# Two blocks of attention and experts in one kernel: the second half's gates get room of their own, the steps stand in another order, and PE gets more filler matmuls

## The chip, the cores and the metric

The program runs on one core of a Trainium2 chip. The metric is the time of one execution on the device in microseconds; lower is better.

## The reference

Input `x` is (4, 256, 128): 4 batches of 256 tokens of width 128. Four residual steps follow each other, all in float32:

```
x = x + attention0(layernorm(x), ctx)       # 16 heads of 8, 64 context rows, tau and delta on the scores
x = x + ffn0(layernorm(x))
x = x + attention1(layernorm(x), ctx)
x = x + ffn1(layernorm(x))

# ffn0(x): x + shared(x) + sum over the top 2 of 16 experts of weight * down(silu(x @ wg) * (x @ wu))
# ffn1(x): 8 experts that each choose 65 of a batch's 256 tokens:
scores   = softmax(x @ router_w.T)                  # (b, s, e)
gate, id = top_k(scores transposed, 65)             # (b, e, 65)
y        = gelu(x[id] @ w1 + b1) @ w2 + b2
out      = zeros.at[id].add(y * gate)
```

## The kernel before, in words

Each engine has one program, written out as a tuple of steps `(step, arguments)`; the last number or numbers of a step are the PSUM banks that it uses (there are 8). An engine takes its steps strictly in this order and waits on semaphores inside them. So the order is a table, one per engine; only the queue of SyncE is written as loops.

The batches are treated one by one in the attentions and in `ffn0`, and in `ffn1` in two halves f = 0, 1 of two batches each. A batch has two tiles of 128 tokens.

Attention of layer l and batch b: `stats` (VectorE, mean and variance), `root` (GpSimd, four small steps, 1/sqrt), `normalise` (ScalarE), `turn_x` (PE transposes x), `xnT_copy`, `project_q`, `q_copy`, `scores` (PE, four banks), `score_max` (VectorE, the row maxima), `turn_max`, `scores_T` and `less_max` (PE, the transposed scores with the maxima taken off), `exp` (ScalarE, into `probs`, one buffer for even batches and one for odd), `values`, `turn_values`, `normalise_att` (VectorE), `turn_att`, `project_out`, `residual` (VectorE, into `xs`). `project_v` leaves the values in one bank until VectorE's `v_prep` has read them.

`ffn0`: `gate`, `route` (top 2), `turn_weights`; SyncE stores the weights to DRAM and loads them broadcast; `up0` 0 to 35 (nine per batch), `tanh0`, `gate_up0`, `weigh0` (GpSimd), `down0`.

`ffn1`, per half f: `router`, `router_softmax`, `router_exp`, `router_scores`, `turn_scores`, then on VectorE `choose_first`, seven `choose_round` and `choose_end`, which find the 65 largest of each row by eights and leave in `slot` the slot number of each chosen token. `score_copy` makes the scores ready for SyncE, which stores them to DRAM and loads them back in twelve broadcasts to 104 partitions, then does the same with `slot`. `gate_slots` (VectorE, five steps of 104 x 512) multiplies the scores by "this slot is mine" and so makes `gatedT`, the matrix that adds an expert's rows back to its tokens. Meanwhile PE turns the slots (`turn_slots`), VectorE makes one-hot matrices of them (`make_onehot`, four steps), PE gathers tokens by these (`gather`), runs `up1` and `down1` of the 8 experts and turns the result (`turn_y`), VectorE and ScalarE copy it to `y` (`y_copy`, `y_copy_last`), and `scatter` multiplies `gatedT` and `y` into the output banks; `finish` adds x and SyncE stores.

`gatedT` of both halves is one place, `gated_wide`. So SyncE loads the second half's scores there only when the first half's scatters are over: `sp.wait_ge(batch_done, BH * f)`. The slots follow in the same queue. `keep_warm(n, bank)` is n matmuls of zeros that nobody reads.

## Time and profile before

| what | us |
|---|---|
| runs | 191.5, 193.01, 193.01 |
| median | 193.01 |
| profiled execution, its own time | 194.31 |
| its span in the profile | 192.5 |
| PE busy | 168.6 (88%) |
| VectorE busy | 121.7 (63%) |
| ScalarE busy | 102.0 (53%) |
| GpSimd busy | 69.4 (36%) |

The busy shares are means over stages. The engines are PE (TensorE matmul), PEld (its weight loads), DVE (VectorE), ACT (ScalarE), POOL (GpSimd), and SPq the queue of SyncE. In a row of the timeline, square brackets at the end hold how long the engine was idle before and who released it; a row can hold several instructions of one kind (x8). An fp32 matmul of the program stands there as two.

### The profile page before, as it was taken

How to read it: one execution, taken by the hardware profiler on the slowest of the kernel's cores; microseconds unless marked ns; L12 is line 12 of the kernel's file. 1: busy time of each engine (PE TensorE's matmuls, PEld its weight loads, DVE VectorE, ACT ScalarE, POOL GpSimd, SP SyncE). 2: the span in 40 equal slices, each digit the busy share in tenths (PEclk: the TensorE clock that was granted, in tenths of full speed). 3: DMA queues.
4: the chain of work that ended last, by engine and by line, in shares of the span. 5: the costliest groups of instructions: out<-in, count | busy, mean ns of one | idle time of the engine just before them, and what ended most of it. 6: DMA issues, size and time to landing. Idle time of an engine off the chain costs nothing.

```text
span 192.5 us, 4167 instructions
## 1 busy us (share of the span) xinstructions
PE 168.6 (88%) x1434; PEld 135.6 (70%) x1434; DVE 121.7 (63%) x364; ACT 102.0 (53%) x271; POOL 69.4 (36%) x154
## 2 busy tenths in 40 slices
PE   7877797899999999999999885689599989999590
PEld 2554466577898878687699643369599978999590
DVE  4779487268997579596663799968316986002700
ACT  3494754784651435647436535558577932858100
POOL 4988000620598667466369611005302020000000
PEclk9999999999999999999999999999859999999969
DMA  5999300000536345200000043022000002513001
GB/s 152 349 444 419 143 5 0 0 7 3 163 96 167 104 139 159 63 0 3 0 2 3 3 106 116 5 64 55 0 0 3 3 0 56 169 51 118 0 0 58
DMA packets 12615, 15.54 MB, mean 81 GB/s; under 512 B 1713, under 2 KB 11825, under 8 KB 12338
## 3 DMA queue, kind: packets, MB, share of 16 engines
q1 hardware_dynamic: 12160, 14.88, 23.9%
q10 hardware_dynamic: 434, 0.38, 0.6%
q8 instruction: 12, 0.20, 0.4%
q14 instruction: 9, 0.07, 0.1%
HBM read 14.62 MB, written 0.64 MB: 79 GB/s over the span
## 4 chain that ended last, share of the span: by engine, by line
PE 48%; DVE 24%; issue 8%; SPq 5%; DMA 5%; ACT 4%; POOL 2%; ACTq 1%; DVEq 0%; POOLq 0%
PE ps L1168 10%; PE ps L1183 7%; DVE smax L771 5%; PE ps L1270 5%; PE ps L1056 4%; PE ps L1237 3%; PE ps L1248 3%; SPq L378 3%; SPq L371 2%; DMA wT_sb<-in_wT 2%; PE ps L1083 2%; DVE sg L843 2%; DVE hid L844 2%; ACT probs L560 2%; PE ps L1022 2%
## 5 line engine op out<-in xcount | busy, mean ns | idle before, releaser
L771 DVE TENSOR_REDUCE smax<-ps 128x16 f32<-128x1024 f32 x16 | 18.9, 1220 | 6.8 <-PE ps L1059 6.1
L560 ACT ACTIVATE probs<-ps 128x512 f32<-128x512 f32 x32 | 17.0, 600 | 10.6 <-PE ps L1094 10.6
L1168 PE MATMUL ps<-xnT,wg_sb 128*128 128x256 f32 x72 | 21.9, 391 | 0.4 <-ACT xnT L538 0.3
L595 ACT ACTIVATE sg<-ps 128x256 f32<-128x256 f32 (+1 forms) x36 | 13.4, 381 | 14.2 <-PE ps L1168 13.5
L646 ACT ACTIVATE wg_sb<-ps,cols_sb 128x130 f32<-128x130 f32 x64 | 17.8, 379 | 3.8 <-PE ps L1248 2.3
L1168 PE MATMUL ps<-xnT,wu_sb 128*128 128x256 f32 x64 | 19.0, 379 | 0.0
L1248 PE MATMUL ps<-wg_sb,w_sb 128*128 128x130 f32 x128 | 18.3, 297 | 0.1
L1183 PE MATMUL ps<-wd_sb,hid 128*128 128x128 f32 x144 | 18.1, 277 | 0.0
L528 ACT ACTIVATE xn<-xs,shift,rstd 128x128 f32<-128x128 f32 x32 | 13.9, 490 | 7.8 <-POOL shift L438 7.7
L435 POOL TENSOR_SCALAR veps<-mv 128x2 f32<-128x2 f32 x16 | 4.3, 270 | 37.2 <-DVE mv L748 36.3
L1183 PEld LDWEIGHTS ps<-wd_sb,hid 128*128 128x128 f32 x144 | 17.2, 192 | 0.4
L1248 PEld LDWEIGHTS ps<-wg_sb,w_sb 128*128 128x128 f32 x128 | 16.9, 209 | 0.8 <-issue 0.3
L924 DVE SCALAR_TENSOR_TENSOR gated_wide<-hid,cols_sb,gated_wide 104x512 f32<-104x512 bf16 x10 | 6.8, 746 | 15.4 <-DMA hid<-slot_rows 15.4
L1237 PE MATMUL ps<-xsel,w_sb 128*128 128x130 f32 x128 | 16.5, 284 | 0.0
L843 DVE SCALAR_TENSOR_TENSOR sg<-sg,ps 128x256 f32<-128x256 f32 x32 | 13.3, 415 | 4.1 <-ACT sg L595 3.9
L1237 PEld LDWEIGHTS ps<-xsel,w_sb 128*128 128x128 f32 x128 | 15.4, 196 | 0.4 <-ACT xsel L616 0.2
L1168 PEld LDWEIGHTS ps<-xnT,wg_sb 128*128 128x128 f32 x72 | 12.2, 189 | 3.7 <-ACT probs L560 1.4
L477 POOL TENSOR_TENSOR hid<-hid,gated_wide 128x256 f32<-128x256 f32 x16 | 11.5, 727 | 8.3 <-DVE hid L844 7.5
L844 DVE SCALAR_TENSOR_TENSOR hid<-sg,ps 128x256 f32<-128x256 f32 x32 | 13.5, 421 | 1.1
L1270 PE MATMUL ps<-y_wide,gated_wide 104*128 104x128 f32 x80 | 11.5, 306 | 2.2 <-DVE y_wide L931 2.1
L1168 PEld LDWEIGHTS ps<-xnT,wu_sb 128*128 128x128 f32 x64 | 12.2, 190 | 1.7
L1270 PEld LDWEIGHTS ps<-y_wide,gated_wide 104*128 104x128 f32 x80 | 10.9, 220 | 2.5 <-DVE y_wide L931 2.4
(146 smaller groups left out, 326.0 us busy)
## 6 DMA issues: line engine op xcount, KB each, us to landing
w_sb<-in_w SPq DMA_DIRECT2D x2, 2048.0 KB, 13.1
wb<-wgt_rows SPq DMA_DIRECT2D x16, 128.0 KB, 3.1
gated_wide<-wgt_rows SPq DMA_DIRECT2D x16, 128.0 KB, 3.0
gated_wide<-score_rows SPq DMA_DIRECT2D x8, 130.0 KB
wg_sb<-in_wg SPq DMA_DIRECT2D x1, 576.0 KB, 6.0
hid<-slot_rows SPq DMA_DIRECT2D x8, 65.0 KB
xs<-in_x SPq DMA_DIRECT2D x4, 128.0 KB, 4.4
wu_sb<-in_wu SPq DMA_DIRECT2D x1, 512.0 KB, 6.8
```

Of the source, the lines that this page charges most:

```text
L528: act.activation(xn[b][:, q, :], xs[b][:, q, :], ACT.Identity, bias=shift[b][:, q:q + 1], scale=rstd[b][:, q:q + 1]).then_inc(xn_ready[b], 1)
L560: act.activation(probs[n % 2][:, 2 * r:2 * r + 2, :], ps[:, bank, :].rearrange("p (j s) -> p j s", j=2), ACT.Exp, scale=ISQ).then_inc(prob ...
L595: act.activation(sg[n % NG0][rows_in], ps[rows_in, bank, 0:S], ACT.Tanh, scale=0.5).then_inc(th0_ready, 1)
L646: ins = act.activation(hid1[e % 2][:, j, :], src, ACT.Gelu, bias=cols_sb[:, C_B1 + NJ * e + j:C_B1 + NJ * e + j + 1])
L771: dve.tensor_reduce(smax[n % 2][:, 0, qt], src, AX.X, ALU.max, negate=True).then_inc(max_read, 1)
L843: link(dve.scalar_tensor_tensor(g[:], g[:], 1.0, ps[:, bank, 0:S], ALU.add, ALU.mult))
L844: dve.scalar_tensor_tensor(hid0[b // BH][:, c, b % BH], g[:], 0.5, ps[:, bank, S:2 * S], ALU.mult, ALU.mult).then_inc(gu_ready, 1)
L1168: ins = pe.matmul(ps[:, bank, k * S:(k + 1) * S], w[:, e, :].rearrange("d e i -> d (e i)"), xnT[b][:], start=True, stop=True)
L1183: ins = pe.matmul(ps[:, bank, q * D:(q + 1) * D], hid0[b // BH][:, c, b % BH, q * P:(q + 1) * P], wd_sb[:, c, :], start=(i == 0 and q == 0 ...
L1237: ins = pe.matmul(ps[:, banks[j // 2], (j % 2) * BH * CAP:(j % 2 + 1) * BH * CAP], w1_sb[:, e, j * P:(j + 1) * P], xsel[:, e].rearrange("p ...
L1248: ins = pe.matmul(ps[:, bank, 0:BH * CAP], w2_sb[:, e, j, :], hid1[e % 2][:, j, :], start=(j == 0), stop=(j == NJ - 1))
L1270: ins = pe.matmul(ps[:, banks[bl], q * D:(q + 1) * D], gatedT[:, m, bl, q * P:(q + 1) * P], y[:, m, bl, :], start=(m + q == 0), stop=(m == ...
```

## The change

`probs`, two buffers for even and odd batches, becomes one tensor `probs_wide` cut in two. `gatedT` becomes a list: the first half's gates stay in `gated_wide`, the second half's lie at the front of `probs_wide`. SyncE waits, ahead of the second half's score broadcasts, for all eight `values` (`av_done`), which are the last readers of `probs`, and no longer for the first half's scatters. The tables of all engines but SyncE are new, with other banks in many steps, and PE's holds 35 filler matmuls instead of 26. No step was added or taken away but `keep_warm`.

```diff
-        probs = [sb(f"probs{i}", [P, NP, S]) for i in range(2)]
+        probs_wide = sb("probs_wide", [P, 2 * NP * S])
+        probs = [probs_wide[:, i * NP * S:(i + 1) * NP * S].rearrange("p (j s) -> p j s", j=NP) for i in range(2)]
...
-        gatedT = gated_wide[0:MS]
+
+        gatedT = [gated_wide[0:MS], probs_wide[0:MS, 0:NM * BH * S].rearrange("k (m b s) -> k m b s", m=NM, b=BH)]
...
                 if f:
-                    sp.wait_ge(batch_done, BH * f)
+                    sp.wait_ge(av_done, NL * B)
...
-                    sp.dma_start(gated_wide[k0:k1, m], rows_e[e][None].broadcast_to([k1 - k0, BH, S])).then_inc(
+                    sp.dma_start(gatedT[f][k0:k1, m], rows_e[e][None].broadcast_to([k1 - k0, BH, S])).then_inc(
...
-                dve.scalar_tensor_tensor(gatedT[:, m], slot_wide[f][:, m], cols_sb[0:MS, C_SN + m:C_SN + m + 1],
-                                         gatedT[:, m], ALU.is_equal, ALU.mult).then_inc(gated_ready, 1)
+                dve.scalar_tensor_tensor(gatedT[f][:, m], slot_wide[f][:, m], cols_sb[0:MS, C_SN + m:C_SN + m + 1],
+                                         gatedT[f][:, m], ALU.is_equal, ALU.mult).then_inc(gated_ready, 1)
...
-                        ins = pe.matmul(ps[:, banks[bl], q * D:(q + 1) * D], gatedT[:, m, bl, q * P:(q + 1) * P], y[:, m, bl, :],
+                        ins = pe.matmul(ps[:, banks[bl], q * D:(q + 1) * D], gatedT[f][:, m, bl, q * P:(q + 1) * P], y[:, m, bl, :],
```

Of VectorE's table, the place of the last `normalise_att` and the last one-hot matrices of the first half:

```diff
-                (choose_end, 0), (normalise_att, 1, 2, 7), (slotT_copy, 0, 6), (make_onehot, 0, 0, 0),
...
+                (choose_end, 0), (normalise_att, 1, 2, 7), (slotT_copy, 0, 5), (make_onehot, 0, 0, 0),
+                (make_onehot, 0, 0, 1), (normalise_att, 1, 3, 6), (make_onehot, 0, 1, 0), (make_onehot, 0, 1, 1),
```

Three places in the order as built follow.

SyncE, from the second half's score store on, with what each row waits for: the store, two of the twelve score broadcasts, the slot store, the first slot broadcast. Before:

```order
L363 DMA score_rows<-score_out 16x256 [waits score_out_ready]
L371 DMA gated_wide<-score_rows 65x2x256 [waits batch_done,score_stored]
L371 DMA gated_wide<-score_rows 39x2x256
L374 DMA slot_rows<-slot 16x256 [waits slot_ready]
L378 DMA hid<-slot_rows 65x2x256 [waits slot_stored]
```

Now, with line numbers 2 higher:

```order
L365 DMA score_rows<-score_out 16x256 [waits score_out_ready]
L373 DMA probs_wide<-score_rows 65x2x256 [waits av_done,score_stored]
L373 DMA probs_wide<-score_rows 39x2x256
L376 DMA slot_rows<-slot 16x256 [waits slot_ready]
L380 DMA hid<-slot_rows 65x2x256 [waits slot_stored]
```

Every row stands where it stood; the first broadcast waits for another semaphore, and the score broadcasts go to another tensor.

PE, from a `down1` ahead of the last turns of x in the second attention to the turn of the second half's scores. L1015 is `turn_x`, L1237 `up1`, L1195 `router`, L1248 `down1`, L1223 `gather`, L1258 `turn_y`, L1203 `turn_scores`. Before:

```order
L1248 MATMUL ps<-wg_sb,w_sb 128x130 x4
L1015 MATMUL ps<-cols_sb,xn 128x128 x4
L1237 MATMUL ps<-xsel,w_sb 128x130 x4
L1195 MATMUL ps<-cols_sb,xnT 128x8 x4
L1248 MATMUL ps<-wg_sb,w_sb 128x130 x8
L1223 MATMUL ps<-hid 128x260 x6
L1258 MATMUL ps<-cols_sb,yT 104x128 x2
L1203 MATMUL ps<-cols_sb,score 16x128 x2
```

Now (each number 3 higher; L1273 is `scatter`):

```order
L1251 MATMUL ps<-wg_sb,w_sb 128x130 x4
L1018 MATMUL ps<-cols_sb,xn 128x128 x4
L1251 MATMUL ps<-wg_sb,w_sb 128x130 x4
L1198 MATMUL ps<-cols_sb,xnT 128x8 x4
L1240 MATMUL ps<-xsel,w_sb 128x130 x4
L1261 MATMUL ps<-cols_sb,yT 104x128 x2
L1240 MATMUL ps<-xsel,w_sb 128x130 x4
L1273 MATMUL ps<-y_wide,gated_wide 128x128 x4
L1206 MATMUL ps<-cols_sb,score 16x128 x2
```

One `up1` moved behind the router. Between router and `turn_scores` stand now an `up1`, a turn, an `up1` and the first scatter, and no longer two `down1`, a gather and a turn.

PE in the first attention, from the third batch's turn of x. L1071 is `turn_max`, L1056 and L1059 `scores`, L1083 and L1094 `scores_T` and `less_max`, L1022 `project_q`. Before:

```order
L1015 MATMUL ps<-cols_sb,xn 128x128 x2
L992 MATMUL ps<-zeros_b 128x512
L1071 MATMUL ps<-ident_b,nm 128x128 x2
L1056 MATMUL ps<-k_blk,q 128x256 x4
L1059 MATMUL ps<-dl_rows,ones_rows 128x256 x4
L1056 MATMUL ps<-k_blk,q 128x256 x4
L1059 MATMUL ps<-dl_rows,ones_rows 128x256 x4
L1083 MATMUL ps<-q,k_blk 128x256 x8
L1094 MATMUL ps<-nmT,head_rows 128x256 x8
```

Now (each number 3 higher):

```order
L1018 MATMUL ps<-cols_sb,xn 128x128 x2
L1059 MATMUL ps<-k_blk,q 128x256 x4
L1062 MATMUL ps<-dl_rows,ones_rows 128x256 x4
L1059 MATMUL ps<-k_blk,q 128x256 x4
L1062 MATMUL ps<-dl_rows,ones_rows 128x256 x4
L1025 MATMUL ps<-xnT,wT_sb 128x256
L1018 MATMUL ps<-cols_sb,xn 128x128 x2
L1074 MATMUL ps<-ident_b,nm 128x128 x2
L1025 MATMUL ps<-xnT,wT_sb 128x256
L1086 MATMUL ps<-q,k_blk 128x256 x8
L1097 MATMUL ps<-nmT,head_rows 128x256 x8
```

The second batch's `scores` moved ahead of the first batch's `turn_max`; two projections and a turn of x stand around that now.

## Rows read from the trace of the kernel before

**Rows 1.** Page: PE clock granted in 40 slices of 4.81 us, in tenths.
```profile
PEclk9999999999999999999999999999859999999969
```

**Rows 2.** Timeline of all engines, the end: start, us, instructions [idle before, releaser].
```profile
158.42 2.02 PE L1270 MATMUL ps<-y_wide,gated_wide 104*128 104x128 f32 x16
...
160.53 4.97 SPq L371 DMA_DIRECT2D gated_wide<-score_rows  x12
...
165.55 0.37 SPq L374 DMA_DIRECT2D slot_rows<-slot  x1
...
176.98 3.40 DVE L924 SCALAR_TENSOR_TENSOR gated_wide<-hid,cols_sb,gated_wide 104x512 f32<-104x512 bf16 x5 [15.16 <-DMA hid<-slot_rows]
...
178.62 0.38 PE L1258 MATMUL ps<-cols_sb,yT 128*104 128x128 f32 x2
...
181.15 1.13 PE L1270 MATMUL ps<-y_wide,gated_wide 104*128 104x128 f32 x8 [2.15 <-DVE y_wide L931]
...
182.34 5.36 PE L1270 MATMUL ps<-y_wide,gated_wide 104*128 104x128 f32 x32
```

**Rows 3.** Timeline of PE around the last turn of x.
```profile
134.06 1.06 PE L1248 MATMUL ps<-wg_sb,w_sb 128*128 128x130 f32 x8
...
137.30 0.63 PE L1015 MATMUL ps<-cols_sb,xn 128*128 128x128 f32 x2 [1.97 <-ACT xn L528]
137.77 1.69 PE L1237 MATMUL ps<-xsel,w_sb 128*128 128x130 f32 x8
139.25 1.71 PE L1195 MATMUL ps<-cols_sb,xnT 128*128 128x8 f32 x8
140.82 3.81 PE L1248 MATMUL ps<-wg_sb,w_sb 128*128 128x130 f32 x16
```

**Rows 4.** Windows of all engines: length, busy PE, PEld, DVE, ACT, POOL, then granted clock.
```profile
138.00:139.00 1.00, 1.00 (x7) 1.00 (x6) 0.00 (x0) 1.00 (x4) 0.00 (x0) 0.51 0.00 0
```

**Rows 5.** Timeline of VectorE, the first half's gates.
```profile
133.18 3.40 DVE L924 SCALAR_TENSOR_TENSOR gated_wide<-hid,cols_sb,gated_wide 104x512 f32<-104x512 bf16 x5 [0.26 <-DMA hid<-slot_rows]
```

**Rows 6.** Windows of GpSimd alone, the last two root steps.
```profile
131.60:133.20 1.60, 1.32 (x4) 1.00 0.22 62
133.20:136.65 3.45, 3.24 (x4) 1.00 0.01 2
```

**Rows 7.** Timeline, the second half's choice of slots on VectorE, then its turn on PE.
```profile
145.94 0.42 DVE L875 MAX8 m<-ps 16x8 f32<-16x256 f32 x1 [3.10 <-PE ps L1203]
...
156.75 1.28 DVE L900 TENSOR_TENSOR slot<-rows 16x256 bf16<-16x256 f32 x1
...
158.17 0.19 PE L1211 MATMUL ps<-ident_b,slot 16*128 16x16 bf16 x2 [0.89 <-DVE slot L900]
```

**Rows 8.** Timeline of the start: row maxima on VectorE, first gate-up matmuls on PE.
```profile
23.11 2.35 DVE L771 TENSOR_REDUCE smax<-ps 128x16 f32<-128x1024 f32 x2 [2.32 <-PE ps L1059]
...
26.92 2.36 DVE L771 TENSOR_REDUCE smax<-ps 128x16 f32<-128x1024 f32 x2 [0.69 <-PE ps L1059]
...
37.56 1.10 PE L1168 MATMUL ps<-xnT,wg_sb 128*128 128x256 f32 x4 [0.35 <-ACT xnT L538]
```

**Rows 9.** Timeline around the first half's router and slots, on PE and VectorE.
```profile
104.27 1.03 PE L1195 MATMUL ps<-cols_sb,xnT 128*128 128x8 f32 x8
...
107.22 0.42 DVE L803 TENSOR_TENSOR xs<-ps,xb 128x256 f32<-128x256 f32 x1 [0.55 <-PE ps L1183]
...
121.90 0.81 PE L992 MATMUL ps<-zeros_b 128*128 128x512 bf16 x3
...
123.20 1.28 DVE L900 TENSOR_TENSOR slot<-rows 16x256 bf16<-16x256 f32 x1
...
124.53 0.20 PE L1211 MATMUL ps<-ident_b,slot 16*128 16x16 bf16 x2 [1.82 <-DVE slot L900]
...
125.09 2.53 DVE L915 TENSOR_TENSOR hid<-iota_slot,slotT 128x520 bf16<-128x520 f32 x4
```

**Rows 10.** Windows: the first feed-forward stage.
```profile
46.00:64.00 18.00, 17.72 (x118) 15.91 (x118) 15.68 (x73) 7.63 (x24) 13.01 (x24) 1.00 0.43 121
```

More of the change, by code:

```diff
@@ L955, in _ @@
[L955 to L958 removed]
+                (clear,), (stats, 0, 0), (stats, 0, 1), (stats, 0, 2), (delta_parts,), (k_direct, 0, 6),
@@ new lines, in _ @@
+                (turn_values, 0, 2, 7), (turn_x, 1, 0, 5), (project_out, 0, 1, 6), (up0, 0, 5), (up0, 1, 7),
+                (gate, 0, 6), (turn_att, 0, 2, 4), (values, 0, 3, 3), (project_out, 0, 2, 5), (up0, 2, 4),
+                (turn_weights, 0, 6), (turn_values, 0, 3, 5), (turn_x, 1, 1, 3), (up0, 3, 7), (gate, 1, 6),
+                (up0, 4, 5), (turn_att, 0, 3, 4), (up0, 5, 7), (project_out, 0, 3, 4), (up0, 6, 3), (up0, 7, 5),
+                (up0, 8, 4), (up0, 9, 7), (up0, 10, 2), (turn_weights, 1, 6), (turn_x, 1, 3, 1), (up0, 11, 0),
@@ new lines, in _ @@
+                (down0, 1, 5, 4), (down0, 1, 6, 4), (up0, 17, 7), (up0, 18, 6), (down0, 1, 7, 4), (up0, 19, 5),
+                (turn_max, 1, 0, 7), (up0, 20, 3), (down0, 1, 8, 4), (down0, 2, 0, 7), (up0, 21, 6), (up0, 22, 5),
+                (scores_T, 1, 0, 0), (less_max, 1, 0, 0), (up0, 23, 6), (turn_x, 2, 1, 5), (up0, 24, 4),
+                (project_q, 1, 1, 5), (up0, 25, 6), (scores, 1, 1, 0), (values, 1, 0, 5), (up0, 26, 6), (up0, 27, 5),
+                (up0, 28, 4), (turn_values, 1, 0, 3), (turn_max, 1, 1, 6), (down0, 2, 1, 7), (up0, 29, 5),
@@ new lines, in _ @@
+                (down0, 3, 3, 5), (turn_x, 3, 1, 7), (down0, 3, 4, 5), (down0, 3, 5, 5), (down0, 3, 6, 5),
+                (down0, 3, 7, 5), (turn_x, 2, 2, 7), (down0, 3, 8, 5), (project_q, 1, 2, 7), (router, 0, 6),
+                (scores, 1, 2, 0), (keep_warm, 2, 7), (turn_scores, 0, 7), (keep_warm, 1, 6), (turn_x, 2, 3, 6),
+                (keep_warm, 2, 5), (project_q, 1, 3, 6), (keep_warm, 3, 5), (scores, 1, 3, 0), (turn_max, 1, 2, 7),
+                (keep_warm, 2, 6), (scores_T, 1, 2, 4), (less_max, 1, 2, 4), (turn_max, 1, 3, 5), (values, 1, 2, 7),
@@ new lines, in _ @@
+                (turn_x, 3, 3, 1), (turn_x, 3, 2, 0), (down1, 0, 1, 3), (router, 1, 5), (up1, 0, 3, 2, 1),
+                (turn_y, 0, 0, 7), (up1, 0, 4, 6, 5), (scatter, 0, 0, 7, 4), (turn_scores, 1, 3), (down1, 0, 2, 0),
+                (down1, 0, 3, 2), (up1, 0, 5, 1, 6), (up1, 0, 6, 5, 3), (up1, 0, 7, 2, 0), (turn_y, 0, 1, 6),
+                (down1, 0, 4, 1), (down1, 0, 5, 6), (turn_y, 0, 2, 1), (scatter, 0, 1, 7, 4), (down1, 0, 6, 5),
+                (down1, 0, 7, 6), (turn_y, 0, 3, 5), (scatter, 0, 2, 7, 4), (turn_y, 0, 4, 6), (turn_slots, 1, 5),
@@ L1330, in _ @@
+                (down1, 1, 7, 7), (turn_y, 1, 3, 6), (scatter, 1, 0, 5, 4), (scatter, 1, 1, 5, 4),
+                (scatter, 1, 2, 5, 4), (turn_y, 1, 4, 7), (scatter, 1, 3, 5, 4), (scatter, 1, 4, 5, 4),
             ):
```

247 lines of the change are left out of this document (112 added, 135 removed).

## The prediction

> **What bounds the kernel now.** I read the page first, its slices by time and the granted clock; then the chain of work that ended last; then the timeline of each engine at the places that the change touches. TensorE (PE) does nearly all that the span is made of, and the granted clock has two dents, around slices 29 and 30 and in the second last [rows 1]. So I looked for three things: waits of PE, stretches at the lower clock, and what each wait is waiting for.
>
> The end [rows 2]. The first half's last scatter ends at 160.44 (158.42 + 2.02). Only then does SyncE issue the twelve broadcasts of the second half's scores into `gated_wide` (160.53, 4.97 us), because they overwrite what that scatter read. The slot numbers have been ready since 158.03, but their store is queued behind and issues at 165.55; VectorE gets to the gates at 176.98. PE has no work from 179.00 to 181.15, since the first `y_copy` stands behind the five gate steps. After that wait the clock falls: 32 scatter matmuls take 5.36 us, where 16 took 2.02 before.
>
> The middle [rows 3]. PE waits 1.97 us at 137.30 for the normalised x of the last batch. What follows runs slow: 8 matmuls of line 1237 take 1.69 us where 8 of the same size on line 1248 take 1.06, the router's 8 take 1.71, and 16 of line 1248 take 3.81 where two times 1.06 is 2.12. The granted clock there is 0.51: the 1.2 GHz level instead of 2.4 [rows 4]. The second dent in the page's row, at the last scatters, I read the same way. The normalised x was late because GpSimd's four steps of the last `root` ran while VectorE worked on the gates (133.18 to 136.58) [rows 5]: 3.24 us busy, where the four steps of the batch before took 1.32 [rows 6].
>
> **The change, part by part.**
>
> 1. Second-half gates in `probs_wide`. SyncE now waits for all `values` matmuls (they feed the attention, long over by then) instead of the first half's scatters. The score broadcasts follow the score store, in time that SyncE spends waiting before, and nothing is queued behind them but the slot store, which waits for `slot` anyway. From slot store to gates the first half shows the price without a blocked queue: `slot` is done at 124.48 and gates start at 133.18, 8.7 us [rows 5, 9]; the second half took 11.43 from its store [rows 2]. So gates begin 8.7 to 11.5 us after `slot`, while PE has some 18.5 us of second-half work left (160.44 to 179.00). The wait of 2.15 goes, and I expect the low clock after it to go as well. What is late next is PE's own work. The end of PE was 187.70, 8.70 after it ran dry; now it is 40 scatter matmuls and one turn: 40 x 2.02 / 16 = 5.05, plus 0.2 for the turn: 5.2. **Term 1: -3.5 us.** If the wait goes and the clock still falls: -2.15. Zero is excluded unless `slot` comes 7 us later against PE than now.
>
> 2. The order around the first half's experts. VectorE now does `normalise_att` of the last batch after two of the four `make_onehot` instead of after all four (2.53 us for four, so -1.3 on that chain) [rows 9], and PE projects each batch out ahead of one `up1` instead of behind it (about -1.0). The last root should therefore start about 1.5 to 2 us sooner. The gates can't start sooner than the broadcasts land, 8.7 us after `slot`. The last root then runs before them in 1.3 us and not 3.2, and x is ready 3.5 to 4 us sooner, against a PE wait of 1.97: that wait is covered. The filler, too, keeps PE from pausing there. What the low clock cost: 1.69 - 1.06 on line 1237, 1.71 - 1.03 on the router (its first-half twin, [rows 9]), 3.81 - 2.12 on line 1248: 0.6 + 0.7 + 1.7 = 3.0 [rows 3]. Further, the second half's scores were turned 5.0 us after its router ended (choice begins at 145.94, router ended at 140.96) [rows 3, 7]; now one `up1`, one turn, one `up1` and 8 scatter matmuls stand between, about 3.2 us at full clock, or 1.7 us less, of which 1.2 was the slow clock that I have counted. On VectorE from there to `slot` nothing shrinks: 12.1 us (145.94 to 158.03) [rows 7]. PE, by contrast, had 0.89 of wait left before it turned the slots. The two paths to that meeting point become shorter by 1.97 + 3.0 + 0.9 = 5.9 on PE, and on VectorE by 1.97 + the slow clock until the router ended (0.6 + 0.7) + 1.7 = 5.0, or a little more since the line-1237 group now stands behind the router. **Term 2: -5.5 us**, bounds -2 (x is ready no sooner than now, only the clock is kept for part) and -6.5.
>
> GpSimd against VectorE: by the rows the four steps took 1.9 us more beside the gate steps [rows 5, 6]. The Trainium skill (SBUF — State Buffer, "SBUF: two separate sides") says that GpSimd and a VectorE operation with two SBUF inputs take the shared port pair in turn, each for a whole instruction, and the loser is blocked. By that rule each of the four could lose one whole gate step of 3.40 / 5 = 0.68 us, 2.7 in all; the trace shows less. Where root and gates meet again (rival D), the sum would be 0.8 us higher by the rule than by the row; where they are apart, both give the same.
>
> 3. The order of the rest. In the first attention, the first half of `scores` no longer shares its four banks with all batches (third and fourth use banks 4 to 7), `scores` of the second batch goes ahead of `turn_max`, and `values` of the third goes ahead of the fourth's. VectorE's row maxima are the bound there: it waited 2.32 and 0.69 us between them [rows 8]. I follow the queue: the second maxima can start some 1.3 us sooner, the third is held by `v_prep` in bank 4 and keeps that 1.3, the fourth about 1.5. The first gate-up matmuls stood at 37.56; they come about 1.5 sooner with the third batch's `values` already behind them. PE is then busy nearly without a break until 107, so most stays. **Term 3: -2.0 us**, bounds 0 (VectorE, nearly as busy there, gives it back) and -3.0. A loss is not excluded but needs a wait the old order did not have; rival C prices it.
>
> 4. Router of the first half. It stood inside the down projections (104.27); now it stands behind them. Then the choice of slots starts after the router and its softmax, not straight after the last residual at 107.22 [rows 9]. The router's 0.9 us leaves the path to the residual, the chain router, softmax, score (about 3 us by the second half's) enters in front of the maxima, and the 1.2 us of residual and statistics and the 0.6 us wait before the maxima are covered by it. **Term 4: +0.5 us**, bounds -0.5 and +1.5.
>
> 5. Filler. 35 filler matmuls instead of 26, 9 more at 0.27 us (0.81 for three), placed where PE waited (1.82 us for `slot`, for instance) [rows 9]. VectorE's choice of slots sets that stretch, so I take 0; if every new one stood in front of ready work it would be 9 x 0.27 = +2.4.
>
> Sum: -3.5 - 5.5 - 2.0 + 0.5 = -10.5. The profiled execution took 194.31 (span 192.5 and 1.8 around it): 194.31 - 10.5 = **183.8**. The median of the runs is 193.01, 1.3 lower, and one run is 191.5. These presumably lose less to the low clock; the new kernel, if it has no such stretch, has nothing to lose there, so I don't take off another 1.3.
>
> **Rivals.**
>
> A (forecast): all terms roughly so, 181.5 to 186.
>
> B: the low clock and a PE wait reappear elsewhere. For it: PE waits of 1.97 and 2.15 were both followed by it, and the new order has waits of that size that I can't place. Against: waits of 1.82 [rows 9] weren't followed by it. Price: one fall and its wait, 3 to 5 us: 187 to 189.
>
> C: terms 3 and 4 together lose instead of gain, because VectorE is nearly as tight as PE from 46 to 64 (15.68 and 17.72 us busy of 18) [rows 10]: +1.5 to +3.5 against the forecast, 185.3 to 187.3.
>
> D: only the broadcasts come early; the last root still meets the gates. It would, if `slot` comes early but the attention chain doesn't. For it: the margin between root and gates is well under 1 us by my count. Price: the root's 1.9 us and perhaps the clock: term 2 shrinks to -2 or 0, 187.3 to 189.5.
>
> E, slower: PE runs the experts at 1.2 GHz for long. It is triggered by a long wait ahead of the second half's gathers (onehots behind `y_copy` in VectorE's queue). At the low level 3.81 us of work was 2.12: 1.7 lost of each 3.8. To undo 10.5 and lose 1.9 more it takes 12.4 / 0.445 = 28 us at that level, all of both expert stages; before, there were about 10. Time 196. I give it little.
>
> **How the numbers follow.** A 0.52, B 0.16, C 0.16, D 0.12, E 0.04 (with any other loss). The likeliest is A: 183.8. The range leaves out the far ends of B and D and the low end of A: 180.5 to 188.5. One per cent (1.9 us, about what a measurement of this kernel can tell) is passed by A to D nearly throughout: faster 0.91; same 0.05, for D or B with a second loss; slower 0.04.
>
> **What will show it.** Score broadcasts into `probs_wide` issued well before the first half's last scatter, and gates of the second half done before PE's last `down1`. No wait over 1 us ahead of the last scatters, and 40 matmuls at about 0.126 us. The last root's four steps at 1.3 us, no wait near 1.97 at the last `turn_x`, a PEclk row of nines to the end. `slot` of the second half 30 us or less after that of the first (33.5 now). First `up0` near 35 to 36. The prediction is wrong if the clock row has a dent elsewhere, if VectorE's maxima in the first attention start no sooner, or if the choice of slots waits for `y_copy`.

## The result and the profile after

| | before | after |
|---|---|---|
| median of the runs, us | 193.01 (191.5 to 193.87) | 182.86 (182.37 to 186.03) |
| ratio, 95% interval | 1 | 0.947 (0.940 to 0.955) |
| profiled execution: time, span | 194.31, 192.5 | 182.65, 180.5 |
| PE, VectorE, ScalarE, GpSimd busy | 168.6, 121.7, 102.0, 69.4 | 166.5, 123.4, 102.0, 67.1 |

Forecast: 183.8, range 180.5 to 188.5. The span lost 12.0 us and PE's busy time only 2.1, so most of the gain is time in which PE waited. Executions of one kernel lay up to 9.5 us apart, the longer ones with PE longer at half rate; the ratios leave those out, but the distances below each come from one profiled execution, and six of them (before, gates_undone, roots_sooner, less_filler, root_first, warm_front) are of such longer ones.

The granted clock by fortieths of the span; the two dents of before [rows 1] are gone and a new one stands at 18 to 27 us:

```profile
PEclk9999889999999999999999999999999999999999
```

The end. SyncE's queue (start, length, what it issues):

```profile
142.93 0.32 SPq L365 DMA_DIRECT2D score_rows<-score_out  x1
144.35 5.52 SPq L373 DMA_DIRECT2D probs_wide<-score_rows  x12
152.34 0.32 SPq L376 DMA_DIRECT2D slot_rows<-slot  x1
```

The second half's gates on VectorE, and PE's end:

```profile
160.80 3.40 DVE L927 SCALAR_TENSOR_TENSOR probs_wide<-hid,cols_sb,probs_wide 104x512 f32<-104x512 bf16 x5 [4.52 <-DMA hid<-slot_rows]
```

```profile
171.82 1.16 PE L1251 MATMUL ps<-wg_sb,w_sb 128*128 128x130 f32 x8
172.81 0.38 PE L1261 MATMUL ps<-cols_sb,yT 128*104 128x128 f32 x2
173.03 2.84 PE L1273 MATMUL ps<-y_wide,probs_wide 104*128 104x128 f32 x24
175.71 0.38 PE L1261 MATMUL ps<-cols_sb,yT 128*104 128x128 f32 x2
175.93 1.95 PE L1273 MATMUL ps<-y_wide,probs_wide 104*128 104x128 f32 x16
```

Against [rows 2]: the broadcasts are issued 8 us before `slot` is stored, the gates begin 8.46 us after that store (8.49 after `slot`) and are done nearly 9 us before PE needs them, no row of PE has a wait, and 40 scatter matmuls take 4.79 us.

The middle. GpSimd's last root, VectorE's gates of the first half, then PE around the last turns of x:

```profile
131.84 0.22 POOL L437 TENSOR_SCALAR veps<-mv 128x2 f32<-128x2 f32 x1
132.15 0.22 POOL L438 TENSOR_SCALAR shift<-mv 128x2 f32<-128x2 f32 x1
132.32 0.71 POOL L439 TENSOR_TENSOR rstd<-veps,mhalf 128x2 f32<-128x2 f32 x1
133.11 0.19 POOL L440 TENSOR_TENSOR shift<-shift,rstd 128x2 f32<-128x2 f32 x1
```

```profile
134.03 3.40 DVE L927 SCALAR_TENSOR_TENSOR gated_wide<-hid,cols_sb,gated_wide 104x512 f32<-104x512 bf16 x5 [2.50 <-DMA hid<-slot_rows]
```

```profile
134.15 0.67 PE L1018 MATMUL ps<-cols_sb,xn 128*128 128x128 f32 x4
135.39 1.13 PE L1251 MATMUL ps<-wg_sb,w_sb 128*128 128x130 f32 x8 [0.57 <-ACT wg_sb L649]
136.36 0.95 PE L1198 MATMUL ps<-cols_sb,xnT 128*128 128x8 f32 x8
```

The root is over at 133.30 and the gates begin at 134.03. The wait of 1.97 us [rows 3] is gone, and the router's eight matmuls take 0.95 us, where they took 1.71. The second half's `slot`:

```profile
151.02 1.29 DVE L903 TENSOR_TENSOR slot<-rows 16x256 bf16<-16x256 f32 x1
```

It ends at 152.31, 27.1 us after the first half's (125.18); before, 33.55 us.

The front. VectorE's first maxima with what follows them, and GpSimd beside them:

```profile
12.16 2.36 DVE L774 TENSOR_REDUCE smax<-ps 128x16 f32<-128x1024 f32 x2 [1.77 <-PE ps L1062]
14.55 0.18 DVE L782 CAST nm<-smax 128x32 bf16<-128x32 f32 x1
14.77 0.65 DVE L783 TENSOR_TENSOR smax<-smax,nm 128x32 f32<-128x32 f32 x1
15.34 0.76 DVE L784 TENSOR_TENSOR nm<-smax,nm 128x32 bf16<-128x32 f32 x1
16.14 0.65 DVE L785 TENSOR_TENSOR nm<-smax,nm 128x32 bf16<-128x32 f32 x1
```

```profile
13.96 2.78 POOL L452 TENSOR_TENSOR xb<-xs,rows_sb 128x256 f32<-128x256 f32 x4
```

In the kernel before, GpSimd's additions had just ended when VectorE's subtractions began:

```profile
13.23 2.09 POOL L450 TENSOR_TENSOR xb<-xs,rows_sb 128x256 f32<-128x256 f32 x3
15.39 0.19 DVE L780 TENSOR_TENSOR smax<-smax,nm 128x32 f32<-128x32 f32 x1
```

PE of the changed kernel, then a window of all engines (last three columns: PEclk, DMA share, GB/s):

```profile
17.64 0.44 PE L1018 MATMUL ps<-cols_sb,xn 128*128 128x128 f32 x2 [0.62 <-DVE v_pad L763]
18.98 0.67 PE L1025 MATMUL ps<-xnT,wT_sb 128*128 128x256 f32 x2 [0.80 <-ACT xnT L541]
20.50 1.84 PE L1086 MATMUL ps<-q,k_blk 32*128 32x256 f32 x16 [0.85 <-ACT q L547]
```

```profile
22.00:24.00 2.00, 2.00 (x29) 1.77 (x25) 0.00 (x0) 1.29 (x3) 0.00 (x0) 0.50 0.00 0
```

Two things happen there. VectorE's three small subtractions take 0.65 to 0.76 us beside GpSimd's `residual_base`; in the kernel before each takes 0.19. PE then waits three times in 4 us, and from about 20.8 to 24.2 its clock is at the 1.2 GHz level: 16 matmuls take 1.84 us, elsewhere 1.15. VectorE reaches the third maxima 12.5 us after the first began; before, 10.7.

Where the 12.0 us of the span went, stage by stage:

| stage | before | after | change |
|---|---|---|---|
| start to first maxima | 12.44 | 12.16 | -0.28 |
| first maxima to first half's `slot` | 112.04 | 113.02 | +0.98 |
| `slot` to `slot` | 33.55 | 27.13 | -6.42 |
| second `slot` to end of PE | 29.67 | 25.57 | -4.10 |
| end of PE to end of span | 4.80 | 2.62 | -2.18 |

### The profile page after: what moved, and what is told of

Same layout as the page of the kernel before. It is cut to its first block, busy times and chain, and to the rows that moved or that the text cites. A ratio compares the mean times of both kernels' runs of the same rounds, so it can differ in the third digit from the quotient of the medians.

```text
span 180.5 us, 4190 instructions
## 1 busy us (share of the span) xinstructions
PE 166.5 (92%) x1443; PEld 132.6 (73%) x1443; DVE 123.4 (68%) x364; ACT 102.0 (57%) x271; POOL 67.1 (37%) x154
## 3 DMA queue, kind: packets, MB, share of 16 engines
q1 hardware_dynamic: 12160, 14.88, 24.6%
## 4 chain that ended last, share of the span: by engine, by line
PE 60%; DVE 23%; issue 7%; DMA 3%; ACT 2%; POOL 1%; SPq 1%; DVEq 0%; POOLq 0%; ACTq 0%
PE ps L1171 13%; PE ps L1186 7%; PE ps L1240 5%; PE ps L1251 5%; PE ps L1059 4%; PE ps L1273 4%; PE ps L1086 3%; DVE rows L886 3%; DVE smax L774 3%; DMA wT_sb<-in_wT 3%; DVE m L885 3%; PE ps L1110 2%; PE ps L1025 2%; PE ps L1122 2%; PE ps L1141 2%
## 5 line engine op out<-in xcount | busy, mean ns | idle before, releaser
L563 ACT ACTIVATE probs_wide<-ps 128x512 f32<-128x512 f32 x32 | 17.0, 606 | 9.1 <-PE ps L1097 9.0
L1186 PE MATMUL ps<-wd_sb,hid 128*128 128x128 f32 x144 | 18.9, 278 | 0.0
L437 POOL TENSOR_SCALAR veps<-mv 128x2 f32<-128x2 f32 x16 | 3.6, 224 | 40.7 <-DVE mv L751 39.9
L1251 PE MATMUL ps<-wg_sb,w_sb 128*128 128x130 f32 x128 | 17.0, 278 | 0.9 <-ACT wg_sb L649 0.9
L1251 PEld LDWEIGHTS ps<-wg_sb,w_sb 128*128 128x128 f32 x128 | 15.4, 190 | 1.6 <-ACT wg_sb L649 1.3
L479 POOL TENSOR_TENSOR hid<-hid,gated_wide 128x256 f32<-128x256 f32 x16 | 11.5, 726 | 6.7 <-DVE hid L847 6.5
L479 POOL TENSOR_TENSOR hid<-hid,wb 128x256 f32<-128x256 f32 x16 | 11.3, 730 | 3.6 <-DVE hid L847 2.0
L995 PE MATMUL ps<-zeros_b 128*128 128x512 bf16 x35 | 10.7, 426 | 1.0 <-DVE zeros_b L716 1.0
L439 POOL TENSOR_TENSOR rstd<-veps,mhalf 128x2 f32<-128x2 f32 x16 | 11.4, 711 | 0.0
```

The source lines that it names most:

```text
L479: pool.tensor_tensor(h, h, wb[b % 2][:, c, :], ALU.mult).then_inc(hid0_ready, 1)
L563: act.activation(probs[n % 2][:, 2 * r:2 * r + 2, :], ps[:, bank, :].rearrange("p (j s) -> p j s", j=2), ACT.Exp, scale=ISQ).then_inc(prob ...
L1186: ins = pe.matmul(ps[:, bank, q * D:(q + 1) * D], hid0[b // BH][:, c, b % BH, q * P:(q + 1) * P], wd_sb[:, c, :], start=(i == 0 and q == 0 ...
L1251: ins = pe.matmul(ps[:, bank, 0:BH * CAP], w2_sb[:, e, j, :], hid1[e % 2][:, j, :], start=(j == 0), stop=(j == NJ - 1))
```

## The experiments

Each kernel is read first by the distances in its profile. From `slot` to `slot` six profiles of the new order agree within 0.06 us (27.13 to 27.19). Three others with the same tables there do not: 27.47 (front_before), 27.67 (router_ahead) and 28.01 (warm_front). In warm_front the first half's gates began 10.17 us after `slot`, in base_later 8.67; in router_ahead the last roots began 0.5 us later after `slot`. So a single distance is good to 0.1 us at best and can be 0.9 off. In the table "none" means that no ratio is on record.

| kernel | median us (before beside it) | ratio, 95% | first maxima at | to `slot` f0 | to `slot` f1 | to PE's end | to the end |
|---|---|---|---|---|---|---|---|
| before | 193.01 | | 12.44 | 112.04 | 33.55 | 29.67 | 4.80 |
| after | 182.86 (193.01) | 0.940 to 0.955 | 12.16 | 113.02 | 27.13 | 25.57 | 2.62 |
| gates_only | 190.4 (190.47) | 0.974 to 0.996 | 13.74 | 111.73 | 30.34 | 25.67 | 3.82 |
| gates_undone | 188.01 (190.47) | 0.953 to 0.973 | 15.80 | 112.61 | 27.13 | 27.21 | 2.65 |
| roots_sooner | 187.9 (190.47) | 0.970 to 0.990 | 14.03 | 111.74 | 31.08 | 29.82 | 2.63 |
| clock_kept | 190.45 (190.47) | none | 12.14 | 112.10 | 30.71 | 29.61 | 2.64 |
| front_before | 185.01 (191.67) | 0.965 to 0.971 | 12.19 | 115.02 | 27.47 | 25.59 | 2.63 |
| base_later | 180.01 (191.67) | 0.937 to 0.945 | 11.87 | 110.47 | 27.15 | 25.56 | 2.65 |
| less_filler | 182.1 (191.67) | 0.948 to 0.956 | 15.71 | 112.57 | 27.13 | 25.59 | 2.60 |
| after_again | 183.8 (191.67) | 0.936 to 0.957 | 11.45 | 110.71 | 27.19 | 25.59 | 2.66 |
| root_first | 187.57 (191.34) | 0.973 to 1.002 | 15.94 | 111.68 | 28.94 | 27.48 | 3.96 |
| router_ahead | 184.67 (191.34) | none | 11.65 | 111.80 | 27.67 | 25.57 | 2.61 |
| warm_front | 181.73 (191.34) | 0.933 to 0.966 | 15.92 | 110.10 | 28.01 | 25.58 | 2.59 |
| base_later_again | 180.27 (191.25) | 0.943 to 0.964 | 11.81 | 110.45 | 27.13 | 25.58 | 2.63 |

**gates_only.** The kernel before with the room and SyncE's wait of the change:

```diff
-                    sp.wait_ge(batch_done, BH * f)
+                    sp.wait_ge(av_done, NL * B)
-        gatedT = gated_wide[0:MS]
+        gatedT = [gated_wide[0:MS], probs_wide[0:MS, 0:NM * BH * S].rearrange("k (m b s) -> k m b s", m=NM, b=BH)]
```

> The kernel before with the second half's gates in the room of the probabilities and SyncE's wait on the eight values, and nothing else: its own tables, banks and filler. If the end's share is worth what the traces show (PE's end 8.70 us after its work ran dry before, 4.85 after), the ratio to the kernel before is 0.980 to 0.982 (3.5 to 3.9 us of 193). Rival: the 2.2 us that the changed kernel also gains between PE's end and the end of the span hang on the gates too; then 0.967 to 0.970 (6 us). Second rival: the broadcasts in the middle of the first half's experts collide with its loads, and the first half's last scatter comes later; then 0.985 to 1.

From the second `slot` to PE's end 25.67 us, the 25.57 of the full change: the room alone does the end, 4.0 us against the profile of before. The ratio of 0.985 (0.974 to 0.996) excludes the first rival and can't tell the forecast from the second one; the distance can. The first half's last scatter ended 2.4 us after the second `slot`, as before (158.23 and 155.81; 160.44 and 158.03). PE's end to the span's end was 3.82 here, so that stretch does not hang on the gates as a fixed 2.2 us. By accident this profile also kept its clock in the middle (wait of 1.43 us, then full rate), hence 30.34.

**gates_undone.** The changed kernel with that undone:

```diff
-        gatedT = [gated_wide[0:MS], probs_wide[0:MS, 0:NM * BH * S].rearrange("k (m b s) -> k m b s", m=NM, b=BH)]
+        gatedT = [gated_wide[0:MS], gated_wide[0:MS]]
-                    sp.wait_ge(av_done, NL * B)
+                    sp.wait_ge(batch_done, BH * f)
```

> The changed kernel with the gates of both halves in one place again and SyncE's old wait for the first half's scatters; order, banks and filler as changed. If room and order add up, it runs 3.5 to 3.9 us above the changed kernel, 186.4 to 186.8 us, ratio to the kernel before 0.965 to 0.968. Rival: in the new order the first half's scatters are over early enough for the broadcasts, and the room is worth little; then 183 to 184.5, ratio 0.948 to 0.956. The trace should show the gates again about 13 us after the slot store, and a wait before the second half's first scatter.

Its gates on VectorE:

```profile
173.12 3.40 DVE L927 SCALAR_TENSOR_TENSOR gated_wide<-hid,cols_sb,gated_wide 104x512 f32<-104x512 bf16 x5 [13.61 <-DMA hid<-slot_rows]
176.44 1.08 DVE L934 COPY y_wide<-ps 104x256 f32<-104x256 f32 x3
```

They begin 17.6 us after `slot` (155.54) and end just as PE runs dry. The loss is 1.64 us (27.21 less 25.57), less than half of the 4.0 that the room gave against before: there PE waited 2.15 us and then worked at low clock (32 scatter matmuls in 5.36 us; 3.73 in gates_only), here it waits 1.37 and keeps its clock. 182.86 and 1.64 are 184.5, the upper end of the rival; its ratio (0.953 to 0.973) rests on two executions and fits both. The order is not what makes the difference. In root_first, which has the old order and the old room, PE's clock held as well:

```profile
179.11 1.13 PE L1272 MATMUL ps<-y_wide,gated_wide 104*128 104x128 f32 x8 [1.57 <-DVE y_wide L933]
180.30 3.74 PE L1272 MATMUL ps<-y_wide,gated_wide 104*128 104x128 f32 x32
```

Its end took 27.48 us, so there the room is worth 1.8 us (27.48 less 25.67). By these profiles the wait costs 1.6 to 1.8 us in either order, and the fall of the clock some 2 more where it follows. It followed waits of 2.15, 2.07 (clock_kept) and 2.29 us (roots_sooner), not those of 1.57 and 1.37.

**clock_kept** separates low clock from wait, in the kernel before:

```diff
-                (turn_x, 3, 2, 3), (turn_x, 3, 3, 2), (up1, 0, 3, 1, 0), (router, 1, 3), (down1, 0, 2, 5),
+                (turn_x, 3, 2, 3), (keep_warm, 8, 1), (turn_x, 3, 3, 2), (up1, 0, 3, 1, 0), (router, 1, 3), (down1, 0, 2, 5),
```

> The kernel before with eight filler matmuls between the last two turns of x, in the wait of 1.97 us, and nothing else. The root still meets the gates and the turn still waits. If the low clock of the next 3 to 6 us was a cost of its own (3.0 us by the rows of before), the ratio is 0.983 to 0.988 (2.3 to 3.3 us). Rival: the clock's loss is hidden behind VectorE's choice of slots and the experts have slack; then 0.995 to 1.0. Second rival: the fillers run past the wait and push all after them; then 1.0 to 1.003.

PE in its profile:

```profile
134.93 1.89 PE L992 MATMUL ps<-zeros_b 128*128 128x512 bf16 x8
136.89 0.62 PE L1015 MATMUL ps<-cols_sb,xn 128*128 128x128 f32 x2
137.35 1.06 PE L1237 MATMUL ps<-xsel,w_sb 128*128 128x130 f32 x8
138.24 0.95 PE L1195 MATMUL ps<-cols_sb,xnT 128*128 128x8 f32 x8
```

The turn is as late as before, the clock stays high, and `slot` to `slot` falls from 33.55 to 30.71: 2.84 us for the low clock alone. gates_only, whose middle is the code of before, is a second witness: it kept its clock by itself and took 30.34. The medians are equal all the same (190.45 and 190.47): with runs of 188.94 to 192.35, this size can't be read from them.

**roots_sooner.** VectorE's last `normalise_att` ahead of two one-hots, PE's `project_out` sooner, in the kernel before:

```diff
-(up1, 0, 0, 5, 4), (project_out, 1, 2, 7), (up1, 0, 1, 6, 3),
-                (project_out, 1, 3, 7),
+(project_out, 1, 2, 7), (up1, 0, 0, 5, 4), (project_out, 1, 3, 7),
+                (up1, 0, 1, 6, 3),
```

> The kernel before with two moves and no other: the last normalise_att of VectorE stands ahead of the first half's last two one-hot matrices, and each project_out of the last two batches one step sooner on PE. The last root then runs about 1.3 us sooner and is over before the gates begin. If the root beside the gates and the wait after it were the cost, the root takes 1.3 us, the wait of 1.97 us before the last turn of x goes, the clock stays high, and the second half's slot comes 4 to 6 us sooner: ratio 0.970 to 0.980. Rival: the wait moves to another step and the clock falls all the same; then 0.990 to 1.0.

The edit missed its aim. The last root ran from 135.42 to 138.11 beside the gates (begun at 134.56) and was long again, 2.58 us busy; PE's wait shrank to 0.88 only because PE came later: after its wait of 1.83 us for the slots the clock had fallen (window's span, PE busy, PEclk, DMA share, GB/s):

```profile
126.00:128.00 2.00, 2.00 (x19) 0.50 0.02 4
```

A fall at a new place, as rival B had it, in place of the one at the turn; 31.08 us is 2.47 less than before. Its ratio, 0.970 to 0.990, holds the expected one and the rival's edge. The run tells nothing of what the root costs apart from the gates.

**root_first** does, with one wait in the kernel before:

```diff
                 if m == 0:
+                    if f == 0:
+                        dve.wait_ge(rstd_ready[3], 4)
                     dve.wait_ge(score_wide_ready[f], 16 * len(SLOT_ROWS))
```

> The kernel before with one wait more and nothing else: VectorE begins the first half's gates only when GpSimd's last root is done. The gates have idle time behind them there (4.4 us before the router's maxima), so their delay costs nothing. If the shared stretch was what made the root long, its four steps take 1.3 us instead of 3.2, the wait before the last turn of x falls from 1.97 us to 0.1 to 0.4, the clock stays high, and slot to slot takes 28.5 to 29.3 us: 33.55 less 3.0 for the clock less 1.4 to 1.9 for the wait. Ratio to the kernel before 0.985 to 0.992 if that one often keeps its clock, 0.975 if it does not. Rival: the wait was PE's, not the root's: the turn waits 1.4 us or more as in the two kernels before this one that kept the clock, and slot to slot stays at 30.3 to 30.7.

GpSimd's last root and PE after it:

```profile
136.37 0.22 POOL L435 TENSOR_SCALAR veps<-mv 128x2 f32<-128x2 f32 x1
136.67 0.22 POOL L436 TENSOR_SCALAR shift<-mv 128x2 f32<-128x2 f32 x1
136.85 0.71 POOL L437 TENSOR_TENSOR rstd<-veps,mhalf 128x2 f32<-128x2 f32 x1
137.63 0.19 POOL L438 TENSOR_TENSOR shift<-shift,rstd 128x2 f32<-128x2 f32 x1
```

```profile
138.09 1.03 PE L1017 MATMUL ps<-cols_sb,xn 128*128 128x128 f32 x4
138.96 1.07 PE L1239 MATMUL ps<-xsel,w_sb 128*128 128x130 f32 x8
```

Apart from the gates the root's steps take 1.34 us, not 3.24; the two turns stand in one row, without a wait; `slot` to `slot` takes 28.94, as expected. Against clock_kept (30.71), which has the clock but not the early x, that is 1.77 us for the wait. The gates begin 10.2 us after `slot` instead of 8.7 and are still in time. This wait is one line, and by the distances it gives 4.6 of the 6.4 us of the middle against before, or 1.4 against gates_only, which had kept its clock. The ratio, 0.973 to 1.002, doesn't show a gain by itself.

**less_filler.** The changed kernel with seven fillers less in the second attention:

```diff
-(keep_warm, 3, 5), (scores, 1, 3, 0), ... (keep_warm, 6, 6), ... (keep_warm, 2, 5), ... (keep_warm, 1, 5),
+(keep_warm, 2, 5), (scores, 1, 3, 0), ... (keep_warm, 3, 6), ...
```

> The changed kernel with the seven filler matmuls that it had more than the kernel before in the second attention taken out. Forecast of the prediction: the filler is free, and its clock protection is not what made the middle quick: same time as the changed kernel within 0.5 us, clock high at 126 to 145 us. Rival: without it the clock falls in the wait for the slots (about 120 to 127 us), and the time from the first half's slot to the second's grows from 27.1 to 29 us or more.

27.13 us from `slot` to `slot` in both, though PE waited 1.05 and 1.56 us ahead of the slots; the clock held there. The seven fillers are neither needed nor a cost here. Nor do they guard the clock: with all of them in place it fell in this stretch in three other profiles (below, after_again).

**front_before.** The changed kernel with the old tables, on all four engines, up to number 11 of `up0`. On PE its front begins:

```diff
-                (keep_warm, 9, 7), (spread_delta, 7), (project_k, 0, 6), (spread_rows, 5), (project_v, 0, 7),
+                (keep_warm, 9, 7), (spread_delta, 7), (project_k, 0, 6), (project_v, 0, 7), (turn_x, 0, 0, 5),
```

> The changed kernel with the tables of all four engines up to the end of the first attention, and up0 and its followers up to number 11, as the kernel before had them, banks and filler too; from there on as changed. If the new order of the front lost 1.7 us, the third maxima stand where before had them, the first up0 comes 23 to 24 us after the first maxima begin instead of 27, and the time from the first maxima to the first half's slot is 1 to 2 us shorter than in the changed kernel (113.0): ratio to the kernel before 0.005 to 0.01 lower than the changed kernel's. Rival: experts and second attention have the slack to take it up, and the slot comes at the same distance; then the same time as the changed kernel within 0.5 us.

115.02 us, worse than both kernels. Its clock was low at 16 to 19 us, and from the first residual to `slot` it took 93.5 us where before took 91.9 and the changed kernel 90.6: so the place where old and new tables meet costs too, as far as can be told. Both expectations missed; the run doesn't judge the new front.

**base_later** goes at the collision instead:

```diff
+                    if s == 0:
+                        pool.wait_ge(max_ready[0], 1)
                     pool.tensor_tensor(xb[b][:], xs[b][:], bo, ALU.add).then_inc(xb_ready[b], 1)
```

> The changed kernel, but GpSimd's four residual_base of the first attention wait for the first batch's maxima. If their running beside VectorE's three small subtractions cost VectorE 1.4 us (0.65, 0.76, 0.65 us in place of 0.19), these take 0.19 us each again, v_prep and the second maxima begin 1.4 us sooner after the first maxima, and the second turn of x and PE's scores follow as much sooner: the first up0 comes 1 to 2 us nearer to the first maxima. Rival: the slow steps have another cause and stay at 0.65 us; or q's path (turn of x, copy, project, copy) holds PE, and the first up0 stays where it is.

VectorE:

```profile
14.47 0.19 DVE L785 TENSOR_TENSOR smax<-smax,nm 128x32 f32<-128x32 f32 x1
14.58 0.18 DVE L786 TENSOR_TENSOR nm<-smax,nm 128x32 bf16<-128x32 f32 x1
14.80 0.19 DVE L787 TENSOR_TENSOR nm<-smax,nm 128x32 bf16<-128x32 f32 x1
```

No subtraction met an addition. The clock held all through, the third maxima came 9.9 us after the first, the first `up0` 24.6 us (27.1 in the changed kernel, 25.1 before), `slot` 110.47 us, 2.55 less than in the first profile of the changed kernel.

**after_again.** No edit.

> The changed kernel once more, with nothing altered, beside the three others and on the chip where they run. The steps from the first maxima on should lie at the same distances as in its first profile (first maxima to slot 113.0, slot to slot 27.1, second slot to PE's end 25.6 us), while the place of the first maxima moves by up to 3.5 us with the landing of the inputs. If the stretch from PE's end to the end of the span, 2.6 us, is the usual one, it is 2.6 again; if it varies, it is anywhere from 2.6 to 4.8.

27.19 and 25.59 us stood. The front did not: `slot` at 110.71, because GpSimd began its four `residual_base` 2.9 us after the maxima began and not 1.8, so only one subtraction was slow (0.75 us), and the clock held in the front. So the 113.0 of the first profile is one outcome of a close race. Of the eight profiles with the new front, the clock fell there in the three with two or three slow subtractions (after, gates_undone, less_filler) and in none of the five with one or none. The end took 2.66 us.

This profile lost its clock at another place, in the second attention. The page's clock row, and the wait ahead of the fall:

```profile
PEclk9999999999999999999999999969999999999999
```

```profile
114.39 0.27 PE L1074 MATMUL ps<-ident_b,nm 128*128 128x128 bf16 x2 [1.64 <-ACT probs_wide L563]
```

Between 116 and 120 us the granted clock was 0.57. It cost next to nothing: from the last residual to `slot` 18.77 us, in base_later, which kept its clock, 18.76. There VectorE's choice of slots sets the pace and not PE. The same wait of 1.64 us stands in all nine profiles of the new order, and a fall followed it in three (this one, router_ahead and warm_front).

The expectation blamed the inputs for the moving start. They account for a part: the first profile waited 0.78 us for `wT_sb` and this one did not, and its first maxima are 0.7 us later. The starts that are 4 us late have another cause (warm_front).

**router_ahead**, on base_later, puts the first half's router back among the down projections and ahead of the last residual:

```diff
-                (down0, 3, 7, 5), (turn_x, 2, 2, 7), (down0, 3, 8, 5), (project_q, 1, 2, 7), (router, 0, 6),
+                (down0, 3, 5, 5), (router, 0, 6), (down0, 3, 6, 5), (down0, 3, 7, 5), (turn_x, 2, 2, 7), (down0, 3, 8, 5),
```

> The changed kernel with residual_base after the first maxima, and with the first half's router and softmax ahead of the last residual of ffn0 on PE, ScalarE and VectorE, as the kernel before had it. VectorE then does its 1.3 us of router work in the 3.65 us that it is idle before that residual; the residual comes 0.9 us later for PE's router. From that residual to the slot 17.3 us instead of 18.8, net 0.5 to 0.7 us sooner slot: distance from the first maxima 109.8 to 110.0 instead of 110.5. Rival: second attention and residual are the chain, the router's 0.9 us is lost on PE, and the slot comes no sooner or up to 0.9 us later.

`slot` came 1.3 us later after the first maxima (111.80 against 110.47), the rival's loss and more. VectorE did the router's steps in idle time, as expected, at 102.37 to 103.71. But ScalarE waited for them ahead of the third batch's `normalise`, and VectorE then waited for that batch's scores. ScalarE's exponential and VectorE's maxima:

```profile
102.82 0.23 ACT L607 ACTIVATE rexp<-rdif 128x32 f32<-128x32 f32 x1 [1.75 <-DVE rdif L868]
107.57 1.22 DVE L781 TENSOR_REDUCE smax<-ps 128x16 f32<-128x1024 f32 x1 [1.65 <-PE ps L1071]
```

So from residual to `slot` it is 18.76 us again, and the residual itself is 1.33 later. It shows the price of this placing, not of every early one; and as its clock also fell for some 3 us on the way to `slot`, one profile can't give the size exactly.

**warm_front**, on base_later, adds filler:

```diff
+                (keep_warm, 2, 6),
                 (project_q, 0, 3, 7),
```

> The changed kernel with residual_base after the first maxima, and with two more filler matmuls in PE's wait of 0.8 us ahead of the last project_q of the first attention. If the clock's fall at 21 to 25 us in some runs of the changed kernel comes after the thin stretch there, all runs of this kernel keep it, granted clock 0.99 or above in each, 179.5 to 180.3 us; the two fillers cost nothing beyond 0.1 us. Rival: the slower runs start late with their inputs and lose the clock elsewhere, and one in four is again 2 us or more above the rest.

Three of six runs lay at 179.35 to 180.05, three at 183.41 to 184.53: the rival. The profile is of one of the latter. PE at its start, and the same place in base_later:

```profile
4.93 1.22 PE L1017 MATMUL ps<-y_wide,ones 1*128 1x256 f32 x2
6.07 1.22 PE L1040 MATMUL ps<-xsel,wT_sb 128*128 128x256 f32 x2
7.23 2.07 PE L1011 MATMUL ps<-y_wide,ones 1*128 1x512 f32 x2
```

```profile
4.76 0.69 PE L1010 MATMUL ps<-y_wide,ones 1*128 1x256 f32 x2
5.39 0.70 PE L1033 MATMUL ps<-xsel,wT_sb 128*128 128x256 f32 x2
6.02 1.12 PE L1004 MATMUL ps<-y_wide,ones 1*128 1x512 f32 x2
```

PE is busy without a wait in both and works at half the rate in the first: here it was not the inputs that made the start late. The first maxima begin at 15.92 against 11.87, 4.05 us later. The clock held in the front, as it had in base_later without the two fillers, so the run doesn't show that they are needed; it fell around 120 to 123 us, in the second attention, so they don't keep it everywhere.

**base_later_again.**

> The changed kernel with residual_base after the first maxima, once more, in five rounds. If that version is the quickest of all, its ratio to the kernel before lies at 0.94 again, with its undisturbed runs at 179.5 to 180.3 us, where the changed kernel has had 179.8 to 186.4. Its profile should show the three small subtractions of the first maxima at 0.19 us each and the first residual 19.9 us after the first maxima begin. Rival: the 180.0 us of its first runs were luck with the landing of the inputs, and it lies at 182 to 184 us like the changed kernel.

Four of six runs at 179.41 to 180.44, two at 183.72 and 184.17 (the 4 us again), and the distances within 0.05 us of the first. It is the quickest version by its medians, 180.0 and 180.3 against 182.9 and 183.8 of the changed kernel. But the intervals of the ratios (0.937 to 0.945 and 0.943 to 0.964; 0.940 to 0.955 and 0.936 to 0.957) overlap, and by the distance to `slot` it is 2.55 us ahead of the changed kernel's first profile and 0.24 ahead of its second. What is shown is that the collision and the fall behind it do not occur; a gain of 2 us is likely, not shown.

## Why the prediction was right, and where not

183.8 was forecast, 182.86 came. Terms 1 and 2 held, term 3 failed, term 4 came about as forecast as far as it can be told apart, and 2.2 us came that no term had. By stages the misses were -0.6 us at the end, -0.9 in the middle, +2.5 in terms 3 and 4 together, -2.2 behind PE's end and -0.3 at the start. They cancel, so that the number came this close is partly luck. Two of the three signs that the prediction named for being wrong did appear: a dent in the clock row elsewhere, and row maxima in the first attention that start no sooner.

**Term 1, the end: held.** Gates 8.49 us after `slot` (just under the forecast 8.7 to 11.5), no wait, scatters at 0.12 us each; PE's end moved from 8.70 to 4.85 us after its work ran dry, -3.85 where -3.5 stood. gates_only shows that the room alone does it. What I had not seen is how much of the term is the clock: where it holds after the wait, the room is worth 1.8 us in the old order and 1.64 in the new one.

**Term 2, the middle: held, -6.42 for -5.5.** Its parts can be told apart: 2.84 us low clock (forecast 3.0), 1.77 the wait of 1.97 with the root apart from the gates, and the remaining 1.81 (28.94 to 27.13) the rest of the order. The forecast for that rest was 0.5 of the scores' turn and, on PE's side, 0.9 of wait. It was too small; which move of the order brings the rest was not tried by itself. The 2.84 is no constant of the old order either: gates_only has the same middle and kept its clock. Against that profile the new order gains 3.2 us in the middle, not 6.4.

**Term 3, the front: failed.** That "the second maxima can start some 1.3 us sooner" was reckoned from the queues of PE and VectorE and from the banks, without GpSimd. The third maxima came 1.8 us later after the first, the first `up0` at 39.29 and not at 35 to 36. The step I left out: GpSimd's `residual_base` moved beside VectorE's small subtractions (+1.5 us on the three), and PE, kept waiting, lost its clock, a small rival B at a place I had not listed. The gain itself was also put too high: without collision and fall, in base_later, the second maxima come 0.95 us sooner after the first than before, the third 0.73, and the first `up0` 0.55, not 1.3 to 1.5. The rest lies further on. From the first residual to the last of `ffn0` before took 74.65 us and base_later 71.82; 0.9 to 1.0 of the difference can be the router's matmuls, which term 4 counts, and what gives the other 1.8 was not tried by itself.

**Term 4, the router: about as forecast.** The residual to `slot` takes 18.75 us instead of 17.26: +1.5, where the prediction had 3 less 1.2 and 0.6 of cover, 1.2. VectorE does the router's and the softmax's steps in its serial chain behind the residual, where before it had idle time for them. Against that stands the router's 0.9 us, which leaves the path to the residual; no run measures it by itself. Together that is +0.6, forecast +0.5. Putting the router back lost 1.3 us (router_ahead); whether another place would gain stays open.

Terms 3 and 4 together forecast -1.5. The first profile shows +0.98, the front without a fall -1.3 (after_again) and -1.6 (base_later): rival C's region in the one, the forecast in the others, though not for the reason given.

**Filler: held.** Zero, by less_filler, for seven of the nine. What it was meant to do, keep the clock, it does not do reliably (after_again).

**Not foreseen: -2.2 us after PE's end.** Of the fourteen profiles eleven have 2.6 us there and three have 3.8 to 4.8: before, gates_only and root_first. All three have the old order, but so have two of the eleven (clock_kept, roots_sooner), which differ from them in nothing behind PE's end; so I read it as varying by execution, and the profile of before as a long one. So 194.31 was an inflated base: without 2.2 there, the forecast would have been 181.6. The extra lies behind the issue of the last stores (in gates_only issued by 182.33, with the span's end at 185.3; in clock_kept by 185.41 and 187.2). What makes their landing long stays open.

Rival D: the root and the gates did stay apart in each profile of the new order, by 0.36 us or more: a margin as thin as the prediction said. The prediction's port rule (the Trainium skill, SBUF — State Buffer, "SBUF: two separate sides") can now be weighed: beside the gates each of the root's four steps lost 0.36 to 0.56 us, never a whole gate step of 0.68. That agrees with each waiting for the rest of the gate step that it met. And in the front VectorE was the loser, 0.46 to 0.58 us on each small step beside additions of 0.69 us.

## What to carry to other kernels

Where small steps of one engine feed the critical path, look at what the other engine of the shared pair does in the same microsecond, and put one semaphore wait in front of the long operation that has slack: root_first and base_later each did it with one line, and in their profiles no fall of PE's clock followed at that place. Price a wait of PE with the clock that may follow it (here 1.97 us cost 1.77, its clock 2.84), but only where PE sets the pace: some 3.4 us at low clock ahead of the first `slot`, under VectorE's choice of slots, cost nothing that shows in after_again (18.77 us against 18.76). A fall that one profile of the baseline shows may be missing in the next, so a gain reckoned from it needs a second profile. Compare versions by distances between marks inside the profile when executions scatter by more than the effect, and check that the baseline's profile has no long tail of its own.
